# Nearest-neighbour search in a graph layer: groups of four candidates, and norms written into PSUM by ScalarE

### What does this kernel compute?

```python
def lap_mul(A, x):
    d = 1.0 / jnp.sqrt(jnp.sum(A, axis=-1))
    return d[:, None] * (A @ (d[:, None] * x))
z = leaky_relu(lap_mul(A, x) @ W1 + b1, 0.1)
sq = jnp.sum(z * z, axis=-1)
d2 = jnp.maximum(sq[:, None] + sq[None, :] - 2.0 * (z @ z.T), 0.0)
S = jnp.exp(-jnp.sqrt(d2 + 1e-10) / 2.0)
S = where(rank of S in its row < 4, S, 0)        # the four nearest nodes
out = layernorm(x + lap_mul(S + A, x) @ W2 + b2)
```

### What was edited?

A candidate is now the best of four nodes, `g*4096 + t*1024 + n` for `t` of 0 to 3, so a row has 2048 candidates and no strided read: ScalarE copies chunk 0 (and 4) of each half out of PSUM, and VectorE folds the other six chunks into it whole. Four candidates are 16 nodes, and `z_dram` is laid out so that one gathered row holds four nodes (2 KB). The 16 differences are squared in two halves, and they are decided three blocks later. For the even chunks ScalarE writes the negated norms into the banks (`seed`) and the products add to them; the norm matmuls stay for the odd chunks, and the norms of the even rows are kept in fp32 instead of three bf16 parts. On GpSimd the doubling moves behind the gathers. `x` for the second pass is reloaded into other places.

```diff
 PE, a block of the search
+                        if cc % 2:
+                            pe.wait_ge(part_kept, 3 * (cc // 2 + 1))
+                            pe.wait_ge(folded, g * 24 + (6 * q + cc - cc // 4))
+                        else:
+                            pe.wait_ge(seeded, g * 16 + (4 * q + cc // 2 + 1))
                         for c in range(2):
...
-                                pe.matmul(ps[:, pair + c, :], zst[:, q % 2, w, :], v[:, cols],
-                                          start=(t == 0), stop=False)
-                            mm = pe.matmul(ps[:, pair + c, :], negsel[:, :], sqp[:, cols], start=False, stop=True)
+                                mm = pe.matmul(ps[:, pair + c, :], zst[:, q % 2, w, :], v[:, cols],
+                                               start=(t == 0 and cc % 2 == 1), stop=(t == 2 and cc % 2 == 0),
+                                               skip_group_check=True)
+                            if cc % 2:
...
+                                mm = pe.matmul(ps[:, pair + c, :], negsel[:, :], sqp[:, cols], start=False, stop=True,
+                                               skip_group_check=True)
 ACT
+            def begin_fours(b, q, g):
+                act.wait_ge(scores_done, b * NS + (4 * g + 1))
+                if g == 0:
+                    act.wait_ge(row_free, b + 1)
+                act.activation(rows[q][:, g, :], ps[:, 0:2, :].rearrange("p c i -> p (c i)"), ACT.Copy
+                               ).then_inc(begun, 1)
+            def seed(b, cc):
+                pair = 2 * (cc % 4)
+                if cc == 6:
+                    act.wait_ge(folded, b * 6 + 5)
+                if cc == 2:
+                    act.wait_ge(folded, b * 6 + 2)
+                if cc == 4:
+                    act.wait_ge(begun, b * 2 + 2)
+                if cc == 0:
+                    act.wait_ge(begun, b * 2 + 1)
+                act.activation(ps[:, pair:pair + 2, :].rearrange("p c i -> p (c i)"), norms[cc // 2], ACT.Copy
+                               ).then_inc(seeded, 1)
+            def rank(b, q, older=True, old=True, following=True):
+                begin_fours(b, q, 0)
+                seed(b, 4)
+                if older:
+                    square_diff(b - 3, 1 - q, 1)
+                seed(b, 6)
+                begin_fours(b, q, 1)
+                if following:
+                    seed(b + 1, 0)
+                if old:
+                    square_diff(b - 2, q, 0)
+                if following:
+                    seed(b + 1, 2)
 DVE
             def fold(b, q, chunks):
                 for cc in chunks:
...
+                    dve.tensor_tensor(rows[q][:, g, :], ps[:, 2 * t:2 * t + 2, :].rearrange("p c i -> p (c i)"),
+                                      rows[q][:, g, :], ALU.max).then_inc(folded, 1)
-            def search(b, q):
-                fold(b, q, (0,))
+            def search(b, q, later=True):
                 best(b - 1, 1 - q)
-                fold(b, q, (1, 2, 3, 4))
+                fold(b, q, (1, 2))
+                if later:
+                    negate(b - 3, 1 - q)
                 find(b - 1, 1 - q)
+                keep_pairs(b - 1, 1 - q)
+                fold(b, q, (3,))
+                if later:
+                    order(b - 3)
                 fold(b, q, (5,))
...
                 fold(b, q, (6,))
...
                 fold(b, q, (7,))
 POOL
             with pool.Fori(0, NB // 2 - 1) as g:
                 for q in range(2):
+                    gather_pairs(g * 2 + q, q, range(TOPK))
                     pool.wait_ge(scores_done, g * (2 * NS) + NS * (q + 1))
                     double(g * 2 + (q + 2), q)
-                    gather_pairs(g * 2 + q, q, range(TOPK))
                     difference(g * 2 + q, q, g + 1)
...
-                pool.tensor_tensor(zg[q], zg[q], zi[:, q:q + 1, :].to_broadcast([P, 2 * TOPK, D]), ALU.subtract
+                pool.tensor_tensor(zg[q], zg[q], zi[:, q:q + 1, :].to_broadcast([P, 4 * TOPK, D]), ALU.subtract
```

More of the change, by code:

```diff
@@ L37 @@
 HP = P // 2
-HSB = SB // 2
 CH = 512
@@ L131, in gnn_kernel @@
         rsum = sb("rsum", [P, SB])
+        part_at = -(-nc.sbuf_base // 32) * 32
         part = sb("part", [P, 2, SB])
@@ L152, in gnn_kernel @@
         stat = sb("stat", [P, 4, BS])
-        ncand = sb("ncand", [P, 2 * TOPK])
+        cands = sb("cands", [P, 2, 4 * TOPK])
+        ncand = sb("ncand", [P, 4 * TOPK])
         sums = nc.alloc_sbuf_tensor_at("sums", [P, 4, SB], F32, offset=sqp_at)
         sums = [rsum[:, :]] + [sums[:, t, :] for t in range(4)] + [part[:, t, :] for t in range(2)] + [rsum[:, :]]
+        norms = [Y[:, 0:BS, :].rearrange("p b d -> p (b d)"), Y[:, BS:2 * BS, :].rearrange("p b d -> p (b d)")] + [
+            nc.alloc_sbuf_tensor_at(f"norm{t}", [P, SB], F32, offset=sqp_at + (2 + t) * SB * 4)[:, :] for t in range(2)]
         xt_all = U
@@ L171, in gnn_kernel @@
         quarter_part = nc.alloc_sbuf_tensor_at("quarter_part", [P, 4 * RING + 1, 2, SB], F32R, offset=ring_at)
-        RAW2, HI2, LO2 = (4, 5, 6, 7, 8), (0, 1, 2, 3), (9, 10, 11)
+        RAW2, HI2, LO2 = (4, 5, 6, 7, 8), (0, 1, 2, 3), (10, 11, 9)
         y_parts = nc.alloc_sbuf_tensor_at("y_parts", [P, 2, 2, BS, D], F32R, offset=Y_at)
@@ L183, in gnn_kernel @@
         zst = nc.alloc_sbuf_tensor_at("zst", [P, 2, 2, P], F32R, offset=rsum_at)
-        odd = ystage2.rearrange("p a h b d -> p (a h) (b d)")
-        rows = [ring[:, 2, 4 * q:4 * q + 4, :].rearrange("p b i -> p (b i)") for q in range(2)]
+        rows = [ring[:, 2, 2 * q:2 * q + 2, :] for q in range(2)]
+        fours = [v.rearrange("p b i -> p (b i)") for v in rows]
         zi = ztmp[:, 0:2 * D].rearrange("p (q d) -> p q d", q=2)
-        zg = [part[:, 1, :], diag.rearrange("p b i -> p (b i)")]
-        zg = [v.rearrange("p (c d) -> p c d", d=D) for v in zg]
-        cand, best8 = [stat[:, 0, :], stat[:, 1, :]], stat[:, 2, :]
+        zg = [ystage2.rearrange("p a h b d -> p (a h b) d"),
+              nc.alloc_sbuf_tensor_at("zg1", [P, 2 * BS, D], F32, offset=part_at + SB * 4)[:, :, :]]
+        cand, best8 = [cands[:, q, :] for q in range(2)], stat[:, 2, :]
         slot8 = stat[:, 3, :].bitcast(U32)
@@ L202, in gnn_kernel @@
              for v in (flat[:, 0:TOPK * D], flat[:, TOPK * D:2 * TOPK * D])]
-        x_again = Y.rearrange("p b d -> p (b d)")
+        x_again = [quarter[:, 10 + t, :, :].rearrange("p b i -> p (b i)") for t in range(2)] + [
+            Y[:, HB * BS:NB, :].rearrange("p b d -> p (b d)")]
+        x_row = [x_again[0][:, 0:SB], x_again[0][:, SB:2 * SB], x_again[1][:, 0:SB], x_again[1][:, SB:2 * SB]] + [
+            x_again[2][:, j * SB:(j + 1) * SB] for j in range(HB)]
         q_hi = nc.alloc_sbuf_tensor_at("q_hi", [P, NB, D], F32R, offset=U_at + 5 * SB * 4)
@@ L249, in gnn_kernel @@
         part_kept = sem("part_kept")
+        norm_kept = sem("norm_kept")
+        seeded = sem("seeded")
         part_off = sem("part_off")
@@ L262, in gnn_kernel @@
         f_step = sem("f_step")
-        odd_ready = sem("odd_ready")
+        begun = sem("begun")
         map_step = sem("map_step")
@@ L358, in plain, with nodes_of @@
             engine.sem_inc(passed, 1)
+        def nodes_of(f):
+            g, t = divmod(f, 4)
+            return z_dram[g * SB:(g + 1) * SB, t * D:(t + 1) * D].rearrange("(b p) d -> p b d", p=P)
         x_rows = x.rearrange("(i b p) d -> i p b d", b=BS, p=P)
@@ L423, in load_second, with load_zi @@
                              at[v // 4, :, v % 4 * 2:v % 4 * 2 + 2, :]).then_inc(raw2_in[place], 16)
[L425 to L433, removed]
+            def load_zi(b):
+                if b > 1:
+                    sp.wait_ge(diff_done, b - 1)
+                sp.dma_start(zi[:, b % 2, :], nodes_of(b // BS)[:, b % BS, :]).then_inc(zi_sem[b % 2], 16)
+            for b in range(2):
+                load_zi(b)
+            for t, v in enumerate(x_again):
+                cols = (t * 2 * SB, (t + 1) * 2 * SB) if t < 2 else (HB * SB, N)
+                sp.dma_start(v, xt[:, cols[0]:cols[1]]).then_inc(x_back, 16)
             for v in range(4):
                 load_second(v)
[L436 to L439, removed]
+            for b in range(2, NB):
+                load_zi(b)
             for v in range(4, 8):
@@ L570, in squares @@
                 pe.wait_ge(zsq_ready, f + 1)
-                if f:
-                    pe.wait_ge(part_kept, 3 * f)
+                if f % 2:
+                    pe.wait_ge(norm_kept, f // 2 + 1)
+                elif f:
+                    pe.wait_ge(part_kept, 3 * (f // 2))
                 else:
@@ L591, in take_off @@
             def take_off(f, t):
-                pe.wait_ge(part_kept, 3 * f + t + 1)
+                pe.wait_ge(part_kept, 3 * (f // 2) + t + 1)
                 for c in range(2):
-                    mm = pe.matmul(ps[:, c, :], mean[:, t, :], sqp[:, f * SB + c * CH:f * SB + (c + 1) * CH],
```

(134 more changed lines are left out.)

### What did one profiled run look like?

One profiled execution on the slowest core, in us unless ns is written; L12 is line 12 of the kernel. 1 busy time (PEld: TensorE's weight loads), 2 busy tenths in 40 slices (PEclk: granted clock), 3 DMA queues, 4 the chain that ended last, 5 costly groups with the idle time before them and its releaser, 6 DMA issues.

```text
span 2853.8 us, 32908 instructions
## 1 busy us (share of the span) xinstructions
PE 2595.9 (91%) x10125; PEld 1732.1 (61%) x10212; DVE 2420.6 (85%) x2152; ACT 1506.1 (53%) x2764; POOL 1146.0 (40%) x757
## 2 busy tenths in 40 slices
PE   2589899998999889999999999999589999999997
PEld 2234344455667665666666666666478777777775
DVE  6556556577989886999999999999889999999987
ACT  1333232225546674444444444444468887888775
POOL 0000000000000022444444444444468889988896
PEclk7789999999999999999999999999889999999998
DMA  9999999999999863111111111111289999999996
GB/s 403 422 421 421 421 422 421 419 387 400 390 374 383 318 220 144 41 41 38 38 41 41 40 40 38 40 41 40 91 308 394 399 405 394 382 403 404 385 359 231
DMA packets 157196, 756.38 MB, mean 265 GB/s; under 512 B 20337, under 2 KB 61490, under 8 KB 74802
## 3 DMA queue, kind: packets, MB, share of 16 engines
q1 hardware_dynamic: 128306, 700.66, 61.3%
q0 software_dynamic: 20480, 50.36, 5.6%
q10 hardware_dynamic: 8320, 4.19, 0.5%
HBM read 742.52 MB, written 12.62 MB: 265 GB/s over the span
## 4 chain that ended last, share of the span: by engine, by line
PE 54%; DMA 18%; POOL 11%; DVE 8%; issue 7%; ACT 3%; SPq 0%; DVEq 0%; ACTq 0%; POOLq 0%
PE ps L645 24%; PE ps L515 9%; DMA quarter<-an 8%; DMA quarter<-at 8%; PE ps L647 7%; PE ps L537 7%; POOL diag L1321 5%; PE ps L561 5%; POOL ystage L1321 4%; DVE quarter_part L1127 2%; DMA diag<-q_dram,part 1%; DVE idx L1053 1%; ACT quarter_part L811 1%; DVE part L901 1%; DVE quarter_part L974 1%
## 5 line engine op out<-in xcount | busy, mean ns | idle before, releaser
L645 PE MATMUL ps<-z_hi,zst 128*128 128x512 f32 x2048 | 877.1, 487 | 2.5 <-DVEq L1034 2.5
L561 PE MATMUL ps<-quarter_part,q_hi 128*128 128x512 f32 x2048 | 638.8, 393 | 36.2 <-DVE quarter_part L1127 31.7
L1127 DVE TENSOR_TENSOR quarter_part<-quarter,quarter_part 128x2048 fp32r<-128x2048 f32 x256 | 595.2, 2368 | 48.7 <-ACT quarter_part L811 36.8
L515 PE MATMUL ps<-quarter,Y 128*128 128x512 f32 x1216 | 548.0, 613 | 44.0 <-DMA quarter<-at 40.4
L785 ACT ACTIVATE ystage<-ps 128x512 f32<-128x512 f32 x512 | 305.5, 597 | 503.2 <-PE ps L647 389.9
L811 ACT ACTIVATE quarter_part<-quarter 128x2048 fp32r<-128x2048 f32 x256 | 489.2, 1919 | 133.2 <-DMA quarter<-at 101.8
L561 PEld LDWEIGHTS ps<-quarter_part,q_hi 128*128 128x128 f32 x2048 | 384.4, 189 | 126.9 <-issue 36.4
L515 PEld LDWEIGHTS ps<-quarter,Y 128*128 128x128 f32 x1216 | 237.9, 197 | 346.7 <-issue 340.2
L645 PEld LDWEIGHTS ps<-z_hi,zst 128*128 128x128 f32 x2048 | 398.2, 194 | 48.8 <-DVEq L1034 3.0
L645 PE MATMUL ps<-z_lo,zst 128*128 128x512 f32 x1024 | 402.1, 393 | 0.0
L561 PE MATMUL ps<-quarter_part,q_lo 128*128 128x512 f32 x1024 | 400.7, 391 | 0.0
(11 more groups left out here) (130 smaller groups left out, 2725.9 us busy)
## 6 DMA issues: line engine op xcount, KB each, us to landing
quarter<-at SPq DMA_DIRECT2D x528, 1024.0 KB, 8.9
quarter<-an SPq DMA_DIRECT2D x112, 1024.0 KB, 22.7
U<-xt SPq DMA_DIRECT2D x2, 2048.0 KB, 9.6
z_dram<-part ACTq DMA_DIRECT2D x8, 512.0 KB, 3.6
ztmp<-z_dram SPq DMA_DIRECT2D x64, 64.0 KB, 1.8
Y<-xt SPq DMA_DIRECT2D x1, 4096.0 KB, 12.4
q_dram<-Y SPq DMA_DIRECT2D x8, 512.0 KB, 4.3
U<-x SPq DMA_DIRECT2D x8, 512.0 KB, 9.2
```

Source lines behind the costliest of these rows:

```text
L515: mm = pe.matmul(ps[:, pair + c, :], Y[:, col * BS + 2 * k + b, :], quarter[:, PLACES[4 * n + k], b, c * CH:(c + 1) * CH], start=(k + b == ...
L561: mm = pe.matmul(ps[:, pair + c, :], w[:, j * BS + 2 * k + b, :], quarter_part[:, a, b, c * CH:(c + 1) * CH], start=(j + k + b == 0 and a ...
L645: pe.matmul(ps[:, pair + c, :], zst[:, q % 2, w, :], v[:, cols], start=(t == 0), stop=False)
L1127: dve.tensor_tensor(quarter_part[:, LO2[v % len(LO2)], :, :], quarter[:, RAW2[v % len(RAW2)], :, :], quarter_part[:, HI2[v % len(HI2)], :, ...
```

### How long did it take before?

| | |
|---|---|
| median of 3 runs | 2845.98 us (2837.62 to 2854.95) |
| profiled execution, its own time | 2855.64 us |
| its span in the profile | 2853.8 us |
| TensorE (PE) busy | 2595.9 us, 91% |
| VectorE (DVE) busy | 2420.6 us, 85% |
| ScalarE (ACT) busy | 1506.1 us, 53% |
| GpSimd (POOL) busy | 1146.0 us, 40% |
| search stage | from about 1082 to 2030 us of the span |

### What was predicted before the run?

The prediction took a ring of waits through TensorE, VectorE and GpSimd as the bound: 15.4 us a block, 0.6 above before, adding some 38 us over 62 blocks, with a couple off for norms; 2880 us, range 2820 to 2920.

### Faster or slower?

Run time went up by 4.5%.

The kernel after takes 2971.43 us (median of four runs, 2968.17 to 2980.38); beside it the kernel before took 2844.69 us. The ratio is 1.0448, with a 95% interval of 1.042 to 1.0477: slower by 126.7 us. The forecast was 2880 us with a range of 2820 to 2920.

A forecast was written before the change was run, and what follows sets the result against it.

The forecast's parts named there:

- TensorE was full before: Search before the change: TensorE busy 200.00 of 200 us at full granted clock, 0.231 us a matmul, 14.8 us a block.
- 56 matmuls cost 12.9 us where 64 cost 14.8: TensorE in a search block: eight norm matmuls fewer, at 0.231 us each, bring its work to 12.9 us.
- VectorE fits in about 12.5 us: VectorE in a search block: searches shrink from 4.42 to about 2.2 us, six whole folds of about 1.22 us.
- ScalarE has room: ScalarE in the search: claimed to have time to spare after the change; no size given.
- The ring over the gathers: Search block: doubling waits behind gathers, those for the find in the next block; about 15.4 us a turn, against 14.8 before.
- twenty matmuls and their drain, 5.0 us: First term of that turn: TensorE's matmuls from its start of block b+1 up to fold 2, 5.0 us.
- a pause of about 2.5 us: TensorE's forecast wait at the start of each search block, as a turn takes 15.4 us where 12.9 would do.
- the forecast excess of 38 us: Search: 0.6 us more a block than the 14.8 of before, over 62 blocks, adds some 38 us.
- The end of the search costs about nothing: End of the search: larger subtraction and eight more squares cost what the shorter best and find save; nothing net.
- the norms of half the rows save a couple of microseconds: Norms of half the rows: a couple of microseconds off the kernel time.
- The way to the other side: Search: doubling not waiting for the gathers' full length, TensorE the limit, 62 x 1.85 us off, about 2730 us; faster 0.22.

### Why was the prediction right in kind and wrong in size?

**Main cause.** The change is slower by 126.7 us because GpSimd doubles TensorE's weights for block b+2 only after it has issued the four gathers of block b, and these wait for VectorE's search for the indices (the find), which stands in block b+1. TensorE so waits for its own scores by way of VectorE and GpSimd, 2.4 us at the start of each of 62 blocks (146.9 us), and runs at a lower clock behind 59 of these pauses. A block takes 16.92 us instead of 14.83. With that one move made in the kernel before, and nothing else, it took 3410.6 us (one run) instead of 2842.1. With the move undone in the changed kernel, and a second limit behind it removed (the negation of 16 sums put on ScalarE instead of VectorE), it took 2730.5 us, 3.9% faster than before.

**TensorE was full before, and 56 matmuls cost 12.9 us where 64 cost 14.8: right.** With both limits out of the way TensorE was busy in 199.91 of 200 us, and a block took 13.2 us.

**VectorE fits in about 12.5 us, and ScalarE has room: right.** In that kernel they were busy in 188.66 and 169.43 of 200 us, which is 12.4 and 11.2 us of its block.

**The ring over the gathers: right, and every term but one.** The forecast added up one turn, from TensorE's start of a block over VectorE and GpSimd to its next start, and put it at 15.4 us; in the trace it is 17.0 us. From the start of fold 2 (VectorE's last fold ahead of the find) to the copied indices: 1.2 + 2.7 forecast, 4.08 measured. From there to the first gather: 0.8, and 0.79. The gathers: 4.7, and 4.72. Two doublings: 0.8, and 0.77. The hand-over to TensorE: 0.2, and 0.13.

**The failed step: twenty matmuls and their drain, 5.0 us.** These are TensorE's matmuls from its start up to fold 2. They measured 6.51 us. The forecast took the pace of a TensorE that never pauses, 0.231 us a matmul, though it had itself worked out a pause of about 2.5 us ahead of them. Behind the pause of 2.24 us the matmuls started 0.43 us apart (the level of 1.2 GHz) and the granted clock of that stretch was 0.64. As these matmuls lie in the ring, nearly each block pays. Filling the pause with ten matmuls whose results are thrown away brought the clock to 0.99 and this term to 4.90 us, and the kernel from 2971.4 to 2904.9 us, where the second limit held it. The missing 1.5 us over 62 blocks are 93 us; with the forecast excess of 38 us that makes 131, near the 134 us by which the search grew. The Trainium skill says of this clock, in "TensorE: Matmul & The Clock Gate", section "What's actually happening", that "the default state is throttled, and activity releases the throttle". The trace agrees: 13 matmuls in the 4.7 us behind a pause (clock 0.64), 22 in the next 4.7 us (1.00). Three blocks of 62 kept 1.00 behind such a pause, so a pause does not always cost this; what decides it stays open.

**The end of the search costs about nothing, and the norms of half the rows save a couple of microseconds: right.** From the end of the search until the second projection resumes 42.2 us became 43.4, and the search begins 3.3 us earlier.

**The way to the other side, about 2730 us if the doubling does not wait for the gathers: right as a price, incomplete as a condition.** Undoing the order alone gave 2904.4 us. With the ring open, GpSimd's subtraction of 4.62 us moved onto VectorE's negation of 16 numbers, which then took 2.3 us in the mean instead of 0.17 and ended with the subtraction; the find, the next gathers and the next subtraction follow it, a second ring of 15.8 us a turn, and a block took 15.7 us. With the negation on ScalarE too, the kernel took 2730.5 us. The negation on ScalarE alone changed nothing (2979.4 us): in the kernel after the subtraction has mostly ended before the negation comes, which then takes 0.17 us. In "SBUF — State Buffer", section "Who interferes with whom", the Trainium skill lists `tensor_scalar` among the operations that can take a pair of ports shared with GpSimd, where the later one waits until the first has finished. The traces agree: in 59 of the 61 blocks where the two met the negation ended within 0.05 us of the subtraction, and the find, which is not in that list, ran beside one in its usual 2.29 us.

### What carries over to other kernels?

When no engine is full, follow one wait around until it returns to its engine, and add up the turn; an instruction that another engine needs early should not stand behind one that needs that engine's result. A pause put ahead of matmuls is not priced by its own length: add the slower matmuls behind it if they lie on the way. After one ring is opened, look at which long GpSimd operation now meets which short VectorE operation before judging what the order was worth.

### What did the runs show of the hardware?

A pause of TensorE of 2.24 us was followed by matmuls of 512 columns that started 0.43 us apart (clock 0.64 over 4.7 us). Of the 62 pauses of this kind (2.1 to 4.2 us), 59 were followed by at most 0.70 and three by 1.00. In the kernel with the doubling ahead of the gathers again, 21 pauses of 0.45 to 1.70 us were all followed by 1.00; of 38 pauses of 1.76 to 2.81 us, 23 were followed by 0.50 to 0.69 and 15 by 1.00.

A VectorE `tensor_scalar` over 16 numbers per partition took up to 3.45 us beside a GpSimd subtraction, against 0.165 us alone. Folds with one input in PSUM (1.22 us), and the find over 2048 numbers (2.29 us), were not lengthened beside it.

Issuing a gather of 2 KB rows took as long as one of 1 KB rows (0.95 us and 1.25 us from one to the next); what grew was the time from the end of the last one to the subtraction that waits for its landing, from 1.9 us to 2.9 us (medians), whether the doubling stood before or behind the gathers.
